# Correction of embedding rows: a full-precision product over 64 rows becomes a split product over 128 rows

### Which function is being tuned?

```python
hit = input_ids[..., None] == ids            # 64 ids
mask = jnp.any(hit, axis=-1)
idx = jnp.argmax(hit, axis=-1)
base = orig_W[input_ids]                     # 8000 x 1024
h = trainable_W @ A_w.T + A_b                # 64 x 16
delta_table = h @ B_w.T + B_b                # 64 x 1024
out = base + jnp.where(mask[..., None], delta_table[idx], 0)
...
h = h + attn(layernorm(h))                   # Mamba block
h = h + ffn(layernorm(h))                    # gated low-rank experts
```

### What does the change do?

The table is computed twice, in partitions 0 to 63 and 64 to 127 (the hidden rows are written twice, so that one product fills 128 rows). ScalarE copies it, rounded, to `table_hl`; VectorE overwrites the lower 64 rows of `table_hl` with the difference between the table and its rounded copy. The selection has the same 64 ids twice. The correction is then a product of 128 rows in the type `F32R` in place of one of 64 rows in `F32`. Ids, selection constants and masks span 128 partitions, and two constants come in two transfers each.

```diff
@@ -83,25 +83,27 @@
     NT, NU = BATCH * TT, DT + 2
     with ExitStack() as ctx:
         m = Mem(nc, ctx, "emb")
-        ids_row = m.sb("ids_row", [N_IDS, BATCH * L], I32)
+        ids_row = m.sb("ids_row", [2 * N_IDS, BATCH * L], I32)
         tok_col = m.sb("tok_col", [P, NT], I32)
         wrap = m.sb("wrap", [P, NT], F32)
         row_f = m.sb("row_f", [P, NT], F32)
         row_of = m.sb("row_of", [P, NT], U32)
-        id_col = m.sb("id_col", [N_IDS, 1], I32)
-        id_row = m.sb("id_row", [N_IDS, N_IDS], I32)
-        same = m.sb("same", [N_IDS, N_IDS])
-        lower = m.sb("lower", [N_IDS, N_IDS])
-        first = m.sb("first", [N_IDS, 2])
+        id_col = m.sb("id_col", [2 * N_IDS, 1], I32)
+        id_row = m.sb("id_row", [2 * N_IDS, N_IDS], I32)
+        same = m.sb("same", [2 * N_IDS, N_IDS])
+        lower = m.sb("lower", [2 * N_IDS, N_IDS])
+        first = m.sb("first", [2 * N_IDS, 2])
         tw = m.sb("tw", [P, KH, N_IDS])
         aw = m.sb("aw", [P, KH, INNER])
         ab = m.sb("ab", [INNER, 1])
         bw = m.sb("bw", [INNER + 1, H])
-        hid = m.sb("hid", [INNER + 1, N_IDS])
-        table = m.sb("table", [N_IDS, H])
+        hid = m.sb("hid", [INNER + 1, 2, N_IDS])
+
+        table = m.sb("table", [2 * N_IDS, H])
+        table_hl = m.sb("table_hl", [2 * N_IDS, H], F32R)
         ident = m.sb("ident", [P, P])
-        diff = m.sb("diff", [N_IDS, 2, P], I32)
-        hit = m.sb("hit", [N_IDS, 2, P])
+        diff = m.sb("diff", [2 * N_IDS, 2, P], I32)
+        hit = m.sb("hit", [2 * N_IDS, 2, P], F32R)
         row = m.sb("row", [P, TT, 1], U32)
         gather = m.sb("base", [P, TT, H])
         h0 = m.sb("h0", [P, 2, H])
@@ -165,7 +167,7 @@
         x_mm = m.sem("x_mm")
         u_st = m.sems("u_st", 2)
         block = ctx.enter_context(nc.Block())
-        N_CONST = 13
+        N_CONST = 15
 
 
         begin, last = TT, NT - 3
@@ -184,9 +186,11 @@
         @block.sync
         def _(sp):
             for dst, src in (
-                (ids_row[:], io["tok_row"].partition_broadcast(N_IDS).rearrange("p a n -> p (a n)")),
-                (id_row[:], io["ids_row"].partition_broadcast(N_IDS).rearrange("p a n -> p (a n)")),
-                (tok_col[:], io["tok_col"]), (id_col[:], io["ids_col"]), (lower[:], io["lower"]),
+                (ids_row[:], io["tok_row"].partition_broadcast(2 * N_IDS).rearrange("p a n -> p (a n)")),
+                (id_row[:], io["ids_row"].partition_broadcast(2 * N_IDS).rearrange("p a n -> p (a n)")),
+                (tok_col[:], io["tok_col"]),
+                (id_col[0:N_IDS, :], io["ids_col"]), (id_col[N_IDS:, :], io["ids_col"]),
+                (lower[0:N_IDS, :], io["lower"]), (lower[N_IDS:, :], io["lower"]),
                 (tw[:], io["tw"]), (aw[:], io["aw"]), (ab[:], io["ab"]),
                 (bw[0:INNER, :], io["bw"]), (bw[INNER:INNER + 1, :], io["bb"]), (ident[:], io["ident"]),
                 (rms_w[:], io["rms_w"]), (rms_mean[:], io["rms_mean"]),
@@ -259,12 +263,13 @@
                 mm = pe.matmul(p_tab[0:INNER, 0:N_IDS], aw[:, k, :], tw[:, k, :],
                                start=(k == 0), stop=(k == KH - 1))
             mm.then_inc(table_ok, 1)
-            pe.wait_ge(hid_ok, 2)
+            pe.wait_ge(hid_ok, 3)
             for c in range(2):
-                mm = pe.matmul(p_tab[0:N_IDS, 512 * c:512 * c + 512], hid[:, :], bw[:, 512 * c:512 * c + 512],
+                mm = pe.matmul(p_tab[:, 512 * c:512 * c + 512], hid[:].rearrange("r e n -> r (e n)"),
+                               bw[:, 512 * c:512 * c + 512],
                                start=True, stop=True)
             mm.then_inc(table_ok, 1)
-            pe.wait_ge(table_ok, 3)
+            pe.wait_ge(table_ok, 5)
 
             def correct(i):
                 pe.wait_ge(hit_ok, i + 1)
@@ -272,7 +277,7 @@
                     pe.wait_ge(h0_ok, i)
                 for c in range(2):
                     mm = pe.matmul(p_tab[:, 512 * c:512 * c + 512], hit[:, i % 2, :],
-                                   table[:, 512 * c:512 * c + 512], start=True, stop=True)
+                                   table_hl[:, 512 * c:512 * c + 512], start=True, stop=True)
                 mm.then_inc(tab_mm, 1)
 
             def turn(i):
@@ -326,9 +331,12 @@
         def _(act):
             act.wait_ge(table_ok, 1)
             act.wait_ge(hid_ok, 1)
-            nc.scalar.activation(hid[0:INNER, :], p_tab[0:INNER, 0:N_IDS], ACT.Identity,
-                                 bias=ab[:, 0:1]).then_inc(hid_ok, 1)
+            for e in range(2):
+                nc.scalar.activation(hid[0:INNER, e, :], p_tab[0:INNER, 0:N_IDS], ACT.Identity,
+                                     bias=ab[:, 0:1]).then_inc(hid_ok, 1)
             act.wait_ge(chain, 1)
+            act.wait_ge(table_ok, 3)
+            nc.scalar.copy(table_hl[:], table[:]).then_inc(table_ok, 1)
 
             def deviation(i):
                 act.wait_ge(mv_ok, i + 1)
@@ -406,7 +414,7 @@
             for i in range(TT):
                 find_row(i)
 
-            dve.tensor_tensor(id_row[:], id_row[:], id_col[:, 0:1].to_broadcast([N_IDS, N_IDS]),
+            dve.tensor_tensor(id_row[:], id_row[:], id_col[:, 0:1].to_broadcast([2 * N_IDS, N_IDS]),
                               ALU.bitwise_xor).then_inc(chain, 1)
             dve.wait_ge(chain, 5)
             dve.tensor_scalar(same[:], id_row[:], 0, None, ALU.is_equal).then_inc(chain, 1)
@@ -418,14 +426,16 @@
             dve.tensor_scalar(first[:, 1:2], first[:, 0:1], -1.0, 1.0, ALU.mult, ALU.add).then_inc(chain, 1)
             dve.wait_ge(chain, 9)
             dve.wait_ge(table_ok, 2)
-            dve.tensor_scalar(table[:], p_tab[0:N_IDS, :], first[:, 1:2], None, ALU.mult).then_inc(table_ok, 1)
+            dve.tensor_scalar(table[:], p_tab[:, :], first[:, 1:2], None, ALU.mult).then_inc(table_ok, 1)
+            dve.wait_ge(table_ok, 4)
+            dve.tensor_tensor(table_hl[N_IDS:, :], table[N_IDS:, :], table_hl[N_IDS:, :], ALU.subtract).then_inc(table_ok, 1)
 
             def mask(i):
                 s = i % 2
                 if i >= 2:
                     dve.wait_ge(tab_mm, i - 1)
                 dve.tensor_tensor(diff[:, s], ids_row[:, P * i:P * i + P],
-                                  id_col[:, 0:1].to_broadcast([N_IDS, P]), ALU.bitwise_xor).then_inc(diff_ok, 1)
+                                  id_col[:, 0:1].to_broadcast([2 * N_IDS, P]), ALU.bitwise_xor).then_inc(diff_ok, 1)
                 dve.wait_ge(diff_ok, i + 1)
                 dve.tensor_scalar(hit[:, s], diff[:, s], 0, None, ALU.is_equal).then_inc(hit_ok, 1)
 
```

### What did one profiled run look like?

The page is one execution under the profiler, slowest core; times in us unless marked ns, Lnnn a source line. Parts: engine busy times, 40 slices in busy tenths (PEclk is TensorE's granted clock), DMA queues, the critical chain, the costliest instruction groups (busy, mean ns, idle before and its releaser), DMA issues. The chain is left out here.

```text
span 4951.3 us, 70458 instructions
## 1 busy us (share of the span) xinstructions
PE 4524.4 (91%) x22732; PEld 3495.4 (71%) x22732; DVE 4041.7 (82%) x3218; ACT 2701.0 (55%) x4809; POOL 3222.6 (65%) x1444
## 2 busy tenths in 40 slices
PE   8968889999999999999999999987775999998999
PEld 3446667777777777677777767766564888887998
DVE  6869999999999999999999999999994333334554
ACT  3456676777777777677667767765553111111111
POOL 1148998999999999899999989999991000000000
PEclk9989999999999999999999999988887999998999
DMA  8974456336434533633543463363345455452221
GB/s 272 323 281 149 152 178 241 134 128 241 143 129 172 202 128 131 242 129 131 195 178 130 156 222 127 141 242 132 112 161 157 138 142 152 141 140 98 76 85 68
DMA packets 375304, 804.50 MB, mean 162 GB/s; under 512 B 63243, under 2 KB 205227, under 8 KB 353612
## 3 DMA queue, kind: packets, MB, share of 16 engines
q1 hardware_dynamic: 365964, 769.40, 45.4%
q0 software_dynamic: 4608, 16.78, 1.1%
q10 hardware_dynamic: 4608, 16.78, 0.8%
HBM read 583.16 MB, written 219.69 MB: 162 GB/s over the span
## 5 line engine op out<-in xcount | busy, mean ns | idle before, releaser
L824 POOL TENSOR_TENSOR ssm_db<-ssm_du,ssm_b_all 128x1024 f32<-128x1024 f32 x1024 | 2425.1, 2403 | 27.2 <-POOL ssm_du L838 19.3
L1173 DVE TENSOR_TENSOR_SCAN ssm_da<-ssm_da,ssm_db 128x1024 f32<-128x1024 f32 x768 | 1753.7, 2283 | 12.1 <-ACT ssm_da L1026 7.4
L870 PE MATMUL ssm_p_in<-xln_in,ssm_w 128*128 128x512 f32 x5712 | 1472.4, 411 | 39.4 <-DMA xln_in<-xln_scratch 21.2
L1026 ACT ACTIVATE ssm_da<-ssm_delta,ssm_par 128x511 f32<-128x511 f32 x2048 | 1328.2, 680 | 0.2 <-issue 0.2
L870 PEld LDWEIGHTS ssm_p_in<-xln_in,ssm_w 128*128 128x128 f32 x5712 | 1081.6, 193 | 311.6 <-issue 67.0
L889 PE MATMUL ssm_p_y<-ssm_ident,ssm_h 128*128 128x128 f32 x8192 | 1071.3, 282 | 160.2 <-POOL ssm_h L831 156.5
L889 PEld LDWEIGHTS ssm_p_y<-ssm_ident,ssm_h 128*128 128x128 f32 x8192 | 970.1, 146 | 323.3 <-POOL ssm_h L831 208.5
L1183 DVE TENSOR_TENSOR ssm_h<-ssm_da,ssm_c_all 128x1024 f32<-128x1024 f32 x768 | 940.4, 1224 | 50.7 <-PE ssm_p_y L889 24.6
L831 POOL TENSOR_TENSOR ssm_h<-ssm_h,ssm_c_all 128x1024 f32<-128x1024 f32 x256 | 619.9, 2421 | 202.6 <-DVE ssm_h L1173 202.6
L1322 PE MATMUL out_p_o<-out_wo_hl,out_y_hl 128*128 128x512 f32 x3072 | 708.2, 393 | 47.5 <-DVE out_wo_hl L1393 37.4
L1322 PEld LDWEIGHTS out_p_o<-out_wo_hl,out_y_hl 128*128 128x128 f32 x3072 | 581.0, 190 | 175.1 <-issue 32.6
(11 more groups left out here) (148 smaller groups left out, 3441.7 us busy)
## 6 DMA issues: line engine op xcount, KB each, us to landing
ssm_w<-w_scratch SPq DMA_DIRECT2D x112, 2048.0 KB, 8.1
xln_scratch<-emb_xhl SPq DMA_DIRECT2D x32, 1024.0 KB, 5.8
ssm_u<-u_scratch SPq DMA_DIRECT2D x128, 256.0 KB, 2.9
ssm_b_all<-bc_scratch SPq DMA_DIRECT2D x64, 512.0 KB, 7.4
ssm_c_all<-bc_scratch SPq DMA_DIRECT2D x64, 512.0 KB, 10.2
ssm_taps<-in_taps SPq DMA_DIRECT2D x128, 256.0 KB, 8.2
w_scratch<-ssm_w SPq DMA_DIRECT2D x16, 2048.0 KB, 8.5
y_scratch<-ssm_y SPq DMA_DIRECT2D x128, 256.0 KB, 3.1
```

The source lines that it names most:

```text
L824: pool.tensor_tensor(db[:, j % DR], du[:, s:s + 1, :].to_broadcast([P, G, L]), b_all[:, G * j:G * j + G, :], ALU.mult).then_inc(db_ok, 1)
L870: mm = pe.matmul(bank[:].rearrange("p (t n) -> p t n", t=TT), w[:, s, a, at:at + P], xln[:, :, c, k, :], start=(k == 0 and n_ == 0), stop= ...
L1026: a = nc.scalar.activation(da[:, j % 2, n_, 1:L], delta[:, s, 1:L], ACT.Exp, scale=par[:, s, G * j + n_:G * j + n_ + 1])
L1173: dve.tensor_tensor_scan(at.rearrange("p n l -> p (n l)"), da[:, j % 2].rearrange("p n l -> p (n l)"), db[:, j % DR].rearrange("p n l -> p ...
```

### What were the times without the change?

| | |
|---|---|
| median of three runs | 4950.56 us (4942.81 to 4953.15) |
| profiled execution: time, span | 4953.12 us, 4951.3 us |
| busy over the span: PE, DVE, ACT, POOL | 91%, 82%, 55%, 65% |
| granted TensorE clock, mean | 0.965 |

### Did it help?

The edit hardly moved the run time (-0.44%).

The kernel takes 4932.62 us (median of five, 4922.2 to 4935.73) where it took 4950.83 us (five runs, 4942.81 to 4953.15). The ratio is 0.9956 with a 95% interval of 0.9945 to 0.9967, that is 16 to 27 us off. The profiled execution has a span of 4930.8 us, 20.5 us less than the 4951.3 us of the one before.

What follows compares the result with a forecast made beforehand. The prediction took TensorE to bound the first stage up to about 270 us, with VectorE and the transfers limiting the gain. Its sum was 4950.6 - 18 + 3 = about 4936 us, range 4921 to 4950.

Steps and rivals of the forecast that it cites:

- the mechanism of the long stretch: First stage up to about 270 us: TensorE sets the pace, the change removes TensorE time, 16 to 20 us come back.
- TensorE set the pace before: First stage up to about 270 us: TensorE busy for all 30.0 us of the windows at 110 and 230 us.
- About 1.3 us freed per tile: Correction of each tile on TensorE: from 1.98 us to 0.7 us, freeing about 1.3 us, 41 us over 32 tiles.
- VectorE lets only part of it through: First stage: VectorE has only some 5 of 30 us free, so most of the freed TensorE time won't reach the end.
- the steps named: First stage: the two steps of three with VectorE's taps, where VectorE was to take over as the limit.
- The transfers as a second wall: Windows at 110 and 230 us: DMA engines 97 and 89% busy, so 200 us can hardly shrink by over about 20 us.
- The start loses 2 to 3 us: Before the first tile: preparation adds 4 to 6 us, the first correction of 3.75 us gets about 2.5 us shorter.
- 4 to 6 had been put: Ahead of the first correction: two more constant transfers, wider broadcast, rounding copy and subtraction add some 4 to 6 us.
- both terms: The forecast sum's two parts: 18 us off in the first stage's long stretch, 3 us added at its start.

### Why was the prediction right on the time, and where its sum was off?

The forecast was 4936 us, with 16 to 20 us back from the long stretch of the first stage (the embedding, up to about 270 us) and 2 to 3 us lost at its start; 4932.62 us was measured, against 4950.83 us before. The time came out because the mechanism of the long stretch was right; of the other two steps one was wrong in its reason and one in its sign.

**The main cause: the cheaper product.** With the whole preparation of the split table kept but the old product put back, the Mamba stage began at 305.65 us and the kernel took 4957.64 us; with the new product it began at 279.54 us and the kernel took 4932.62 us. The product by itself is worth 26.1 us at the end of the first stage, and the preparation costs 3.6 us of it (302.08 to 305.65 us).

**TensorE set the pace before: right.** It was busy for 30.0 of 30 us in the windows at 110 and 230 us. When half of the statistics was left out of the kernel before, 20.5 us less for VectorE, the first stage ended only 2.5 us sooner and the kernel took 4951.19 us, as long as ever.

**About 1.3 us freed per tile: right, a little low.** The next product began 1.91 us after a correction started before the change, and 0.53 to 0.63 us after it in most tiles with the change; taken together with the product ahead of it, a correction takes about 1.5 us less (2.87 us before, 1.32 and 1.41 us after). The two products of a tile went from four records to two, and a record in the full type takes up 0.43 us (the step from one weight load to the next), twice that of the split kind (0.22 us: 12 weight loads of the big split product follow each other in 2.58 us after the change). The Trainium skill, "FP8 and Floating Point Precision", section "TensorE Precision Notes", states that true FP32 takes four passes through the array. The trace agrees: one product of 512 columns takes up 0.86 us in the full type and 0.22 us in the split kind, a quarter.

**VectorE lets only part of it through: right in the main, but not in the steps named.** Between the start of the low halves of the fifth tile (65.04 us before, 62.88 us after) and those of the last one (290.59 and 267.85 us) the stretch went from 225.6 to 205.0 us, 20.6 us less. Of these, 3.7 us lie in the sixth tile's step alone (13.12 to 9.40 us), where one correction still ran at the long duration of the start: the first projection began 3.71 us after it before, 0.99 us after it with the change. The other 16.9 us are about half of the some 35 us that 24 corrections freed. The forecast put the limit into the two steps of three in which VectorE applies its taps. Of three consecutive steps, 5.76, 7.91 and 11.59 us became 5.75, 7.77 and 8.89 us: VectorE fills the one without taps and one of those with taps, and in the other, which alone shrank by much, it still waits 1.30 us for a projection. With half of the statistics left out of the changed kernel the first two fell by 0.62 us each, the third stayed at 8.90 us, and the stage ended 12.6 us sooner (266.99 us; kernel 4916.55 us).

**The transfers as a second wall: wrong.** From a DMA share of 89 to 97% the forecast concluded that the 200 us of the stretch can hardly shrink by more than about 20 us at the same bytes. By the mean of the two shares, 93%, that would even have been 14 us; the size came out by accident. The share rose to 101%, and with less work for VectorE the same bytes went through 12.6 us faster still. With 15 weight blocks (7.9 MB) left out, the share fell to 83 and 84% between 170 and 230 us and the stage ended only 2.3 us sooner, most of it one wait of 1.9 us for a store. With the change this was the only wait of a compute engine for a transfer that the profile names between 60 and 250 us, so the share alone wasn't a limit at this pace. At the faster pace with half of the statistics VectorE's waits for stores grew to 4.4 us.

**The start loses 2 to 3 us: wrong in sign.** The preparation was a little cheaper than forecast (the first correction starts 3.5 us later, 4 to 6 had been put), but only the first correction was counted as shorter. The first three are in one chain with the additions between them, because the accumulator is a single buffer, and each went from 3.75 to 1.19 us. The low halves of the first tile start at 35.88 us in place of 38.14: the start gains 2.3 us. With the preparation and the old product they started at 41.57 us, so the cheaper product gives back 5.7 us before the first tile is done.

Together, 2.3 + 20.6 = 22.9 us by the last tile's low halves, 22.5 us at the start of the Mamba stage; the median shows 18.2 us, and the difference is within the scatter of the 4.6 ms behind it. The forecast had 15 us (18 less 3): both terms were too low by 2.6 and 5.3 us.

### What carries over to other kernels?

Where one engine is full in every window and a second one at 80%, a cut in the first returned here what the second one's list allowed, step by step: lay the steps side by side, and see in which the second engine waits at all, and whether the wait ends a chain that runs through both. A DMA share near 100% was a reason to look for engines that wait for a transfer, and here no limit by itself. The one-off preparation ahead of the first tile was paid in full, so count beside it every repeat of the shortened operation in the chain behind it, at the duration it has there.

### What did the runs show of the hardware that was not expected?

The first corrections take 1.9 and 1.7 times as long as later ones: 3.75 against 1.98 us before, 1.19 against 0.70 us after. The transposes do the same, 1.97 against 1.04 us, while the granted clock of those windows reads 1.00. Before the change this lasts until about 69 us, 4 us into the projections, and after it until about 62 us: there the step from one weight load to the next falls from 0.85 to 0.43 us. So the row of an operation in the stretch in question had to price it, and the clock column alone would have missed it; what caused it no row says.

After the change the granted clock dips once in the long stretch, to 0.81 and 0.85 between 90 and 100 us, behind a wait of 1.30 us of TensorE; one half of a projection takes 5.22 us there in place of 3.59. A longer wait, 1.86 us up to 144.36 us, was followed by no dip (1.00 from 142 to 150 us), so the wait isn't shown to be the cause. Before, the clock read 1.00 throughout. The dip cost nothing: that tile's step took 7.76 us before and after.

The DMA share of a window can read over 1.00 (1.01 at 368 GB/s after the change, 1.01 at 386 GB/s with less work for VectorE), and more bytes per second went through at the same share.
